# Sum over heads moved from GpSimd to TensorE, and the multiply by the inverse shared by VectorE and GpSimd

## What was changed

GpSimd adds only the first step, eight pairs of heads. TensorE adds the eight results by eight accumulating matmuls with the f32 identity into PSUM, between the scores and the values of its step, one unit behind the subtraction. VectorE inverts the sum from PSUM into PSUM, copies the inverse to SBUF, and multiplies ten heads; GpSimd multiplies the other six by the copy. The values wait for both.

```diff
--- before.py
+++ after.py
@@ -2119,7 +2119,8 @@
     RB, PVB = 6, 7
     UNITS = Q_TILES * KT
     LAG, E_SLOTS = 3, 5
-    SUM_OPS = 4
+    REST = 6
+    MOST = heads - REST
     with ExitStack() as held:
         k_st = tile(nc, held, "k_heads", [P, heads, S], BF16)
         q_st = tile(nc, held, "q_heads", [P, 2, heads, QW], BF16)
@@ -2129,6 +2130,7 @@
         m_half = tile(nc, held, "max_half", [P, 2, QW], BF16)
         e_st = tile(nc, held, "e_heads", [P, E_SLOTS, heads, QW])
         s_a = tile(nc, held, "sum_a", [P, 2, 8, QW])
+        r_sb = tile(nc, held, "inverse_sb", [P, 2, QW])
         o_sb = tile(nc, held, "o_heads", [P, TW])
         with phase(nc, "kv_in") as (block, kv_in):
             @block.sync
@@ -2142,10 +2144,10 @@
             def _(dve):
                 dve.tensor_scalar(neg_ident[:, :], C.identb[:, :], -1.0, None, ALU.mult)
         with nc.Fori(0, T // (QW * Q_TILES)) as qp, phase(
-                nc, "q_in0", "q_in1", "s_psum", "half_max", "max_done", "less_max", "exp_done", "sum_step", "inverted",
-                "p_done", "pv_done", "o_ready", "stored") as (
-                block, q_in0, q_in1, s_psum, half_max, max_done, less_max, exp_done, sum_step, inverted,
-                p_done, pv_done, o_ready, stored):
+                nc, "q_in0", "q_in1", "s_psum", "half_max", "max_done", "less_max", "exp_done", "pairs_done", "sum_ready",
+                "inverted", "copied", "most_done", "rest_done", "pv_done", "o_ready", "stored") as (
+                block, q_in0, q_in1, s_psum, half_max, max_done, less_max, exp_done, pairs_done, sum_ready,
+                inverted, copied, most_done, rest_done, pv_done, o_ready, stored):
             q_in = (q_in0, q_in1)
             pairs = C.ps[:, 0:2 * SLOTS, :].rearrange("p (s b) t -> p s (b t)", b=2)
 
@@ -2167,10 +2169,11 @@
                 at = slot_of(u, 0)
                 return pairs[0:rows_of(u), at:at + 2, :].rearrange("p s (h q) -> p q s h", q=QW)
 
+            def total(u):
+                return C.ps[0:rows_of(u), RB, 0:QW]
+
             def inverse(u):
-
-                at = (u % 2) * QW
-                return C.ps[0:rows_of(u), RB, at:at + QW]
+                return C.ps[0:rows_of(u), RB, QW:2 * QW]
 
             def token_cols(n):
 
@@ -2224,9 +2227,20 @@
                                              skip_group_check=True)
                         last.then_inc(less_max, 1)
 
+                def sum_heads(u):
+                    kw = rows_of(u)
+                    pe.wait_ge(pairs_done, u + 1)
+                    if u:
+                        pe.wait_ge(most_done, u)
+                    for n in range(heads // 2):
+                        last = pe.matmul(total(u), C.ident[0:kw, 0:kw], s_a[0:kw, u % 2, n, :], start=n == 0,
+                                         stop=n == heads // 2 - 1)
+                    last.then_inc(sum_ready, 1)
+
                 def values(u):
                     kw, kt = rows_of(u), u % KT
-                    pe.wait_ge(p_done, u + 1)
+                    pe.wait_ge(most_done, u + 1)
+                    pe.wait_ge(rest_done, u + 1)
                     if kt == 0 and u:
                         pe.wait_ge(o_ready, u // KT)
                     for i in range(heads // HG):
@@ -2245,6 +2259,8 @@
                     for g in (2 * u + SLOTS, 2 * u + SLOTS + 1):
                         if g < 2 * UNITS:
                             scores(g)
+                    if 1 <= u <= UNITS:
+                        sum_heads(u - 1)
                     if u >= LAG:
                         values(u - LAG)
 
@@ -2295,12 +2311,15 @@
                 def normalise(u):
 
                     kw = rows_of(u)
-                    dve.wait_ge(sum_step, SUM_OPS * (u + 1))
-                    dve.reciprocal(inverse(u), s_a[0:kw, u % 2, 0, :]).then_inc(inverted, 1)
+                    dve.wait_ge(sum_ready, u + 1)
+                    dve.reciprocal(inverse(u), total(u)).then_inc(inverted, 1)
                     dve.wait_ge(inverted, u + 1)
-                    e = e_st[0:kw, u % E_SLOTS]
-                    r = inverse(u).rearrange("p (a q) -> p a q", a=1).to_broadcast([kw, heads, QW])
-                    dve.tensor_tensor(e, e, r, ALU.mult).then_inc(p_done, 1)
+                    if u >= 2:
+                        dve.wait_ge(rest_done, u - 1)
+                    dve.tensor_copy(r_sb[0:kw, u % 2, :], inverse(u)).then_inc(copied, 1)
+                    e = e_st[0:kw, u % E_SLOTS, 0:MOST, :]
+                    r = inverse(u).rearrange("p (a q) -> p a q", a=1).to_broadcast([kw, MOST, QW])
+                    dve.tensor_tensor(e, e, r, ALU.mult).then_inc(most_done, 1)
 
                 maximum(0)
                 maximum(1)
@@ -2311,17 +2330,24 @@
 
             @block.gpsimd
             def _(pool):
+                def scale_rest(u):
+                    kw = rows_of(u)
+                    pool.wait_ge(copied, u + 1)
+                    e = e_st[0:kw, u % E_SLOTS, MOST:heads, :]
+                    r = r_sb[0:kw, u % 2, :].rearrange("p (a q) -> p a q", a=1).to_broadcast([kw, REST, QW])
+                    pool.tensor_tensor(e, e, r, ALU.mult).then_inc(rest_done, 1)
+
                 for u in range(UNITS):
                     kw = rows_of(u)
+                    if u >= 2:
+                        scale_rest(u - 2)
                     e, a = e_st[0:kw, u % E_SLOTS], s_a[0:kw, u % 2]
                     pool.wait_ge(exp_done, 2 * (u + 1))
                     if u >= 2:
-                        pool.wait_ge(inverted, u - 1)
-                    pool.tensor_tensor(a, e[:, 0:8, :], e[:, 8:16, :], ALU.add).then_inc(sum_step, 1)
-                    for level in range(1, SUM_OPS):
-                        n = 8 >> level
-                        pool.wait_ge(sum_step, SUM_OPS * u + level)
-                        pool.tensor_tensor(a[:, 0:n, :], a[:, 0:n, :], a[:, n:2 * n, :], ALU.add).then_inc(sum_step, 1)
+                        pool.wait_ge(sum_ready, u - 1)
+                    pool.tensor_tensor(a, e[:, 0:8, :], e[:, 8:16, :], ALU.add).then_inc(pairs_done, 1)
+                scale_rest(UNITS - 2)
+                scale_rest(UNITS - 1)
 
 
 def xattn_l3(nc, C, A, W):
```

## The program it belongs to

```python
    def _L3_xattn_ref(q, k, v, Wq, Wk, Wv, Wo):
        E, H = 256, 16
        D = E // H
        ...
        qh = _split_heads(q @ Wq.T)
        kh = _split_heads(k @ Wk.T)
        vh = _split_heads(v @ Wv.T)
        scores = jnp.einsum('bhqd,bhkd->bhqk', qh, kh) / jnp.sqrt(jnp.asarray(D, dtype=qh.dtype))
        attn = jax.nn.softmax(scores, axis=1)
        heads = jnp.einsum('bhqk,bhkd->bhqd', attn, vh)
        return _merge_heads(heads) @ Wo.T
```

## Where the time went without the edit

| | before |
|---|---|
| time, median of 3 runs | 5466.66 us (5465.03 to 5467.91) |
| profiled execution, its time | 5462.57 us |
| profiled execution, its span | 5460.9 us |
| granted TensorE clock, mean | 0.881 |
| busy: TensorE, VectorE, ScalarE, GpSimd | 4413.0, 3641.1, 2201.0, 1736.2 us |

### One profiled run, no edit

How to read it: one execution, slowest core, us unless ns; L and a number is a source line. 1 busy time by engine, 2 the same in 40 slices (tenths; PEclk the granted TensorE clock), 3 DMA queues, 4 the chain that set the end, 5 groups by cost and what they waited for, 6 DMA issues and landing times. The chain is left out here.

```text
span 5460.9 us, 70878 instructions
## 1 busy us (share of the span) xinstructions
PE 4413.0 (81%) x26306; PEld 1856.5 (34%) x26306; DVE 3641.1 (67%) x5210; ACT 2201.0 (40%) x3346; POOL 1736.2 (32%) x1087
## 2 busy tenths in 40 slices
PE   5897996637899888788999899978984777677775
PEld 2232332313222336432222222234432444344443
DVE  6886887564777121347777677722245999899995
ACT  1676775202466412433555455511122333233331
POOL 0000000010000000004666566610004888688882
PEclk7898998868899889898999999998996877787777
DMA  4111010002100003242020202030024000000000
GB/s 126 27 29 25 17 28 24 0 0 67 33 16 10 20 5 108 94 148 59 20 51 20 51 20 51 20 116 0 0 82 66 7 8 9 9 8 6 9 6 21
DMA packets 198910, 193.57 MB, mean 35 GB/s; under 512 B 66603, under 2 KB 170475, under 8 KB 197944
## 3 DMA queue, kind: packets, MB, share of 16 engines
q1 hardware_dynamic: 198584, 189.25, 13.3%
HBM read 122.71 MB, written 59.89 MB: 33 GB/s over the span
## 5 line engine op out<-in xcount | busy, mean ns | idle before, releaser
L1219 ACT ACTIVATE a2e_st<-ps,fp_cols 128x512 f32<-128x512 f32 (+1 forms) x832 | 534.1, 685 | 466.1 <-PE ps L1086 465.6
L2267 ACT ACTIVATE e_heads<-ps 128x1024 f32<-128x1024 f32 (+1 forms) x416 | 403.0, 1020 | 778.7 <-PE ps L2223 778.7
L898 DVE TENSOR_REDUCE a2mx_part<-ps 128x1 f32<-128x512 f32 x1088 | 587.2, 569 | 186.3 <-PE ps L880 185.4
L1015 POOL TENSOR_TENSOR a2acc<-a2acc,a2e_st 128x1536 f32<-128x1536 f32 (+1 forms) x176 | 619.9, 3522 | 262.9 <-ACT a2e_st L1219 260.6
L2320 POOL TENSOR_TENSOR sum_a<-e_heads 128x1024 f32<-128x1024 f32 (+1 forms) x208 | 489.2, 2352 | 617.9 <-ACT e_heads L2267 617.1
L2324 POOL TENSOR_TENSOR sum_a<-sum_a 128x512 f32<-128x512 f32 (+5 forms) x624 | 509.9, 817 | 48.9
L2212 PE MATMUL ps<-q_heads,k_heads 96*128 96x128 bf16 (+1 forms) x3328 | 313.1, 253 | 252.1 <-ACT e_heads L2267 165.3
L1086 PE MATMUL ps<-a2q_st,a2k_st 128*128 128x512 f16 (+3 forms) x1664 | 484.0, 383 | 14.3 <-issue 9.4
L898 DVE TENSOR_REDUCE a0mx_part<-ps 128x1 f32<-128x512 f32 (+1 forms) x816 | 424.6, 565 | 100.1 <-PE ps L880 96.8
L2303 DVE TENSOR_TENSOR e_heads<-e_heads,ps 128x2048 f32<-128x2048 f32 (+1 forms) x208 | 475.6, 2287 | 7.2
L1111 PE MATMUL ps<-a2e_st,a2v_st 128*64 128x512 f32 (+1 forms) x1664 | 448.8, 618 | 0.0
(11 more groups left out here) (367 smaller groups left out, 6621.3 us busy)
## 6 DMA issues: line engine op xcount, KB each, us to landing
w<-in_L_ffn_w SPq DMA_DIRECT2D x16, 1024.0 KB, 7.4
a2q_st<-scr_q SPq DMA_DIRECT2D x54, 256.0 KB, 4.8
a2k_st<-scr_k SPq DMA_DIRECT2D x15, 800.5 KB, 11.2
a2v_st<-scr_v SPq DMA_DIRECT2D x5, 1664.0 KB, 19.0
scr_k<-k_part SPq DMA_DIRECT2D x32, 256.0 KB, 2.4
scr_q<-q_part SPq DMA_DIRECT2D x32, 256.0 KB, 2.4
scr_o<-a2on SPq DMA_DIRECT2D x32, 256.0 KB, 2.1
attended<-scr_o SPq DMA_DIRECT2D x4, 2048.0 KB, 17.2
```

Of the source, the lines that this page charges most:

```text
L898: last = dve.tensor_reduce(to, src, AX.X, ALU.max)
L1015: eng.tensor_tensor(a, first, e_st[0:kw, t % E_SLOTS, heads_, :], ALU.add).then_inc(mine, 1)
L1219: last = act.activation(to, src, ACT.Exp, scale=exp_scale[0:kw, :])
L2267: act.activation(e_st[0:kw, u % E_SLOTS, HP * half:HP * half + HP, :], half_unit(u, half), ACT.Exp).then_inc(exp_done, 1)
```

## On the chip

Change in run time: +1.8%.

| | before | after |
|---|---|---|
| time, median | 5465.84 us (5458.78 to 5467.91) | 5563.62 us (5563.02 to 5565.98) |
| ratio to before | | 1.0179, interval 1.0164 to 1.0194 |
| profiled execution, its time and span | 5462.57 and 5460.9 us | 5565.98 and 5564.1 us |
| granted TensorE clock, mean | 0.881 | 0.925 |

What follows compares the result with a forecast made beforehand. VectorE bounds the kernel before at about 5.6 us a unit; afterwards TensorE does, at 3.26 + 2.1 + 0.95, about 6.3. That is 0.7 us times 208, or 145 us more, plus 20 us for the clock: 5630 us, range 5560 to 5730.

Steps and rivals of the forecast that it cites:

- sign: Whole kernel's time: slower at a chance of 0.86, same 0.04, faster 0.10.
- VectorE's saving falls into idle time: Softmax over heads: VectorE saves an estimated 0.6 us a unit, which falls into idle time because TensorE sets the unit.
- GpSimd's six heads: GpSimd swaps three small adds (2.6 us) for six heads of multiply, about 1.8 us, and stays below the period.
- TensorE's unit: TensorE's fixed order, subtraction to values: 3.26 + 2.1 + 0.95, about 6.3 us a unit, so TensorE sets it.
- 2.1 for the sum: Eight f32 128x128 matmuls between scores and values: sixteen instructions, about 2.1 us, from eight taking 1.16 us.
- the allowance of 20 us: TensorE's clock: a busier TensorE should hold it higher, but 20 us more were allowed for stretches at 1.2 GHz.
- That VectorE sets the unit before: Kernel before, softmax over heads: VectorE, busy 1108.77 of 1163 us, sets a unit of about 5.6 us.
- The other side: Accumulating matmuls pass in half the time, TensorE's unit stays below 5.3 us: about 5400 us; faster had 0.10.

## Afterwards

### Why the prediction was right in sign and mechanism, and too large in size

**The cause.** The eight f32 identity matmuls stand in TensorE's in-order program, between the scores and the values, where TensorE waits for nothing, and hold it for 1.93 us a unit. That makes TensorE's program 6.10 us long. From subtraction to subtraction a unit took 5.66 us on average before and 6.13 after, and 0.47 us times 208 units is the 98 us that were measured. With only such matmuls added to the kernel before, accumulating zeros that nothing waits for, the kernel took 5563.05 us, against 5563.62 us with the whole change: they alone are the loss.

**VectorE's saving falls into idle time: right.** The prediction took 0.6 us a unit off VectorE. Its operations for a unit with one maximum went from 2.29 + 0.95 + 2.29 to 2.29 + 0.97 + 0.29 + 1.48 us, 0.5 us less, and none of it reached the end: VectorE then idled 125.8 us ahead of the reciprocal, for TensorE's sum. GpSimd's six heads took 1.81 us where the prediction had 1.8, and GpSimd stayed below the period, as forecast, busy 769 of 1163 us. With the multiply put back on VectorE alone the changed kernel took 5568.28 us, no faster and no slower within its interval. With four of the eight matmuls left out, so that the sum lacks half of the heads, it took 5374.27 us, at a unit of 5.21 us. TensorE set that unit too, waiting only 4.8 us in all for maxima, but VectorE's old work, 5.40 to 5.91 us a unit, would not have fitted into it: the saving is real, and counts as far as TensorE's program is short enough.

**TensorE's unit: right in its parts, 0.2 us too long.** The prediction summed 3.26 us up to the end of the scores, 2.1 for the sum and 0.95 for the values, about 6.3. The trace after has 3.15, 1.93 and 1.02, together 6.10. The term that was most mis-sized is the sum: it was scaled up from a run of eight instructions that took 1.16 us from first start to last end, with only a part of the last matmul's tail taken off. What counts in a row of matmuls is the distance from start to start: sixteen instructions hold TensorE for 1.93 us, 0.12 us each, and the values start before the modelled end of the last, at 2.00 us. Times 208 the 0.2 us are 42 us of the 66 that the prediction was too high. The result lies only 4 us above the lower end of the range.

**The clock: the allowance of 20 us was not needed.** The prediction expected a busier TensorE to hold a higher clock, and added 20 us for stretches at 1.2 GHz. The granted clock rose from 0.78 to 0.98 in the stage, with TensorE's busy time in the same 1163 us up from 846 to 950. The Trainium skill, "TensorE: Matmul & The Clock Gate", section "What's actually happening", says that the default state is throttled and activity releases the throttle; the trace agrees, with 0.98 against 0.78.

**That VectorE sets the unit before: right on the whole, with units of three lengths.** The prediction read one unit, with one maximum and at full clock, of 5.40 us. The next one in the trace has its maximum in two halves, and TensorE waits longer for it: from 4805.47 to 4811.38 are 5.91 us at full clock.

```profile
4811.38 1.04 PE L2223 MATMUL ps<-max_top,neg_identb 128*128 128x512 bf16 x4 [1.58 <-DVE max_top L2293]
```

In other stretches of the kernel before the granted clock is 0.50:

```profile
4312.00:4318.00 6.00, 5.68 (x53) 3.36 (x52) 5.81 (x4) 1.94 (x2) 4.67 (x5) 0.50 0.01 3
```

```profile
4317.78 1.89 PE L2223 MATMUL ps<-max_top,neg_identb 128*128 128x512 bf16 x4
...
4319.99 1.95 PE L2212 MATMUL ps<-q_heads,k_heads 96*128 96x128 bf16 x16 [0.32 <-ACT e_heads L2267]
...
4321.87 1.94 PE L2235 MATMUL ps<-e_heads,v_heads 128*32 128x128 f32 x32
...
4323.73 1.80 PE L2223 MATMUL ps<-max_top,neg_identb 128*128 128x512 bf16 x4
```

Here TensorE goes from values to subtraction without idle time, 5.95 us for a unit, and sets that one. Over several units VectorE still set the pace, as quicker units followed: inside the first pass, from 4208 to 4738 us, it waited only 4.9 us in all for TensorE's scores, never longer than 0.5 us at once.

The average unit is 5.66 us, a little above the 5.6 that the prediction worked with: it counted 202 units in its window, and GpSimd's 796 instructions there, four a unit, make 199. That is some 12 us more by which the forecast loss was too large.

**The other side, that the matmuls pass in half the time: it did not come, and its price was near.** They took 1.93 us where the prediction had 2.1. It put about 5400 us on half the time; with half of the matmuls the kernel took 5374.27 us.

**Place counts, not only amount.** With all eight matmuls kept, but four of them moved between the two halves of the scores, where TensorE had waited 0.29 us for an exponential, that wait was gone, a unit took 5.69 us and the kernel 5472.74 us: 91 us of the loss come back with the same work. At 1.0015 times the kernel before (1.0005 to 1.0024) that order is still no gain.

### What to carry to other kernels

Before work is moved onto an engine that looks partly idle, lay its program of one unit out in order and see where its waits are: here TensorE's program without the sum makes 4.17 us at full clock (6.10 less 1.93), the average unit left it 1.49 us of room, the moved work took 1.93 us, and the unit grew by 0.47, about what exceeds the room. Look at more than one unit, as they can differ: 5.40 and 5.91 us stood side by side here. Work that stands where the engine waits anyway costs only what does not fit into the wait: four matmuls, half of the 1.93 us, moved into such a place gave 0.41 us a unit back. Price a run of instructions by the distance from start to start, and an f32 matmul as two instructions.

### What the runs showed of the hardware

**VectorE and GpSimd on SBUF.** With the inverse moved from PSUM to SBUF (and half of the sum ahead of the scores), so that VectorE's multiply of 128x1280 reads two SBUF tensors, its mean went from 1476 to 2020 ns, and GpSimd's multiply of 128x768 beside it went from 1815 to 2981 ns. Of the 208 multiplies on VectorE 14 took 5.8 to 5.9 us; one of 5.88 us began while GpSimd added, and outlasted two more GpSimd operations of 1.81 and 2.35 us. With the inverse in PSUM the two overlapped undisturbed in every unit: VectorE's took 1472 to 1478 ns and GpSimd's 1807 to 1826, and in the unit shown they started 0.16 us apart. The copy of 0.29 us that keeps one operand in PSUM for VectorE and one in SBUF for GpSimd is small beside the 0.54 and 1.17 us by which the two multiplies were longer without it; no run moved the inverse alone, so its worth in the kernel's time is not measured. The Trainium skill, "SBUF — State Buffer", section "SBUF: two separate sides", describes the pair of ports that VectorE and GpSimd share as an exclusive lock that one instruction holds to its end; the 5.88 us case agrees, as the multiply ended 1.35 us after the last of GpSimd's operations, and there the multiply that waited let two operations go first that began after it.

**A busier engine got a faster clock.** Adding matmuls that do nothing useful raised the granted clock in the stage to 0.98, from 0.78. It could not pay here: in the kernel before VectorE set the pace on the whole, waiting for TensorE only 4.9 us in 530, so TensorE's clock had little to give back, while the added 1.93 us a unit made TensorE's program the longer one, 6.10 us. With four matmuls in the sum the clock was still 0.99, at 5.21 us a unit.
